# Flamingo block: the product that normalises the first attention's probabilities moved from VectorE to GpSimd

### What does this kernel compute?

```python
h_q = (x @ w_q.T).reshape(b, lq, H, DH)      # x: rmsnorm of the layernorm
h_k = (key_value_states @ w_k.T).reshape(b, lk, H, DH)
h_v = (key_value_states @ w_v.T).reshape(b, lk, H, DH)
score = jnp.einsum('bqhd,bkhd->bhqk', h_q, h_k) + position_bias[None]
score = jnp.where(m, score, -jnp.inf)
score = jax.nn.softmax(score, axis=-1)
score = jnp.where(m, score, 0.0)
attn = jnp.einsum('bhqk,bkhd->bqhd', score, h_v).reshape(b, lq, H * DH)
out = attn @ w_out.T
```

### What does the change do?

VectorE keeps the reciprocal and the product with `rowany` (8 values per row and head, now `reciprocals`). The product of the probabilities with them is done on GpSimd, as one 128x512 product per half with the sums broadcast along the keys, in place, at four points of GpSimd's order of splits: after `o 1` (head 0), `v 1` (head 1), `v 3` (head 2) and `k 4` (head 3). The semaphores are the same; GpSimd now waits for `s_rsum` and raises `s_prob`.

```diff
--- before.py
+++ after.py
@@ -445,6 +445,9 @@
 SPLITS = [("q", 1), ("k", 1), ("o", 0), ("o", 1), ("q", 2), ("v", 0), ("k", 2), ("v", 1), ("q", 3), ("v", 2), ("k", 3),
           ("v", 3), ("q", GH), ("k", GH), ("o", 2), ("o", 3)]
 N_SP = len(SPLITS)
+
+
+NORMALIZED_AFTER = [("o", 1), ("v", 1), ("v", 3), ("k", GH)]
 N_NF = GH * NLEV
 
 
@@ -591,10 +594,20 @@
             pool.sem_inc(s_whi, N_SP)
             pool.sem_inc(s_wlo, N_SP)
             with pool.Fori(0, GROUPS) as g:
+                def normalize(h):
+                    for j in range(2):
+                        part = prob[:, h % 2, half(j)].rearrange("p (b k) -> p b k", b=QUAD)
+                        sums = rsum[:, h % 2, QUAD * j:QUAD * (j + 1)]
+                        pool.wait_ge(s_rsum, nth(4 * GH, g, 4 * h + 2 * j + 1))
+                        pool.tensor_tensor(part, part, sums.unsqueeze(2).broadcast_to([P, QUAD, S]),
+                                           ALU.mult).then_inc(s_prob, 1)
+
                 for n, (m, i) in enumerate(SPLITS):
                     if n < GH:
                         load_nf4(g, n)
                     split(g, m, i)
+                    if (m, i) in NORMALIZED_AFTER:
+                        normalize(NORMALIZED_AFTER.index((m, i)))
 
         @block.scalar
         def _(act):
@@ -745,18 +758,13 @@
                         dve.tensor_reduce(nmax[:, h % 2, QUAD * j:QUAD * (j + 1)], part, AX.X, ALU.max,
                                           negate=True).then_inc(s_max, 1)
 
-                def normalize(h):
+                def reciprocals(h):
                     for j in range(2):
                         sums = rsum[:, h % 2, QUAD * j:QUAD * (j + 1)]
                         dve.wait_ge(s_exp, nth(2 * GH, g, 2 * h + j))
                         dve.reciprocal(sums, sums).then_inc(s_rsum, 1)
                         dve.wait_ge(s_rsum, nth(4 * GH, g, 4 * h + 2 * j))
                         dve.tensor_tensor(sums, sums, M.rowany[:, QUAD * j:QUAD * (j + 1)], ALU.mult).then_inc(s_rsum, 1)
-                        dve.wait_ge(s_rsum, nth(4 * GH, g, 4 * h + 2 * j + 1))
-                        for b in range(QUAD * j, QUAD * (j + 1)):
-                            last = dve.tensor_scalar(prob[:, h % 2, tile(b)], prob[:, h % 2, tile(b)],
-                                                     rsum[:, h % 2, b:b + 1], None, ALU.mult)
-                        last.then_inc(s_prob, 1)
 
                 def attn_low(h):
                     for j in range(2):
@@ -775,19 +783,19 @@
                 bias_and_max(0)
                 nf4_begin(0)
                 nf4_levels(2)
-                normalize(0)
+                reciprocals(0)
                 nf4_levels(20)
                 for h in (1, 2, 3):
                     if h > 1:
                         bias_and_max(h - 1)
-                        normalize(h - 1)
+                        reciprocals(h - 1)
                     nf4_levels(6 if h == 2 else 5)
                     attn_low(h - 1)
                     nf4_levels(2)
                 bias_and_max(3)
                 for t in range(4):
                     add_out(0, t)
-                normalize(3)
+                reciprocals(3)
                 for t in range(4, NB):
                     add_out(0, t)
                     nf4_levels(1 if t < NB - 1 else 4)
```

### What does the profiler show before the change?

How to read it: one execution, slowest core, us unless ns; L and a number is a source line. 1 busy time by engine, 2 the same in 40 slices (tenths; PEclk the granted TensorE clock), 3 DMA queues, 4 the chain that set the end, 5 groups by cost and what they waited for, 6 DMA issues and landing times. The chain is left out here.

```text
span 1611.1 us, 25958 instructions
## 1 busy us (share of the span) xinstructions
PE 1498.7 (93%) x7452; PEld 1232.2 (76%) x7484; DVE 1193.7 (74%) x2342; ACT 838.8 (52%) x1949; POOL 449.8 (28%) x425
## 2 busy tenths in 40 slices
PE   4879999999999999999999996999988999699999
PEld 3657887878878888878788885888767788477777
DVE  7588788798888888887997977222554886878843
ACT  5276475575665664764755754231324897133221
POOL 4322332333143243223332420000015554033300
PEclk8899999999999999999999997999999999899999
DMA  4411310301212112103003103120003442133201
GB/s 166 175 38 41 99 46 20 111 33 61 70 52 77 41 46 85 54 25 111 33 27 104 39 7 111 59 76 1 1 9 105 101 97 62 42 112 101 64 14 40
DMA packets 72637, 102.91 MB, mean 64 GB/s; under 512 B 13648, under 2 KB 39632, under 8 KB 72528
## 3 DMA queue, kind: packets, MB, share of 16 engines
q1 hardware_dynamic: 63920, 84.73, 17.0%
q0 software_dynamic: 2560, 8.39, 1.8%
q10 hardware_dynamic: 6080, 8.98, 1.5%
HBM read 86.15 MB, written 13.83 MB: 62 GB/s over the span
## 5 line engine op out<-in xcount | busy, mean ns | idle before, releaser
L202 DVE SCALAR_TENSOR_TENSOR ncode<-nsign,ncode 128x512 f32<-128x512 bf16 (+1 forms) x462 | 373.5, 808 | 60.7 <-ACT nsign L640 29.8
L640 ACT ACTIVATE nsign<-nnorm 128x512 bf16<-128x512 f32 x480 | 285.2, 626 | 69.2 <-DVE ncode L202 62.1
L1624 PE MATMUL pj<-xT_hi,wT_hi 128*128 128x512 f32 x352 | 142.6, 405 | 15.2 <-DVE wT_lo L1528 7.9
L582 POOL CAST qk_hi<-raw_qk 128x512 fp32r<-128x512 f32 x64 | 47.9, 748 | 383.7 <-PE pj L818 369.7
L1626 PE MATMUL pj<-xT_hi,wT_lo 128*128 128x512 f32 x352 | 139.6, 396 | 0.0
L1625 PE MATMUL pj<-xT_lo,wT_hi 128*128 128x512 f32 x352 | 139.1, 395 | 0.0
L648 ACT ACTIVATE prob<-prob,nmax 128x128 f32<-128x128 f32 x256 | 99.3, 389 | 52.1 <-DVE nmax L745 52.1
L816 PE MATMUL pj<-cT_hi,qk_hi 128*128 128x512 f32 x264 | 111.0, 420 | 0.2 <-ACT V L612 0.2
L771 DVE SCALAR_TENSOR_TENSOR acc<-pj,tg,acc 128x512 f32<-128x512 f32 x128 | 93.3, 745 | 21.7 <-PE pj L818 21.7
L816 PE MATMUL pj<-v_hi,cT_hi 128*128 128x512 f32 x256 | 102.7, 401 | 6.5 <-ACT V L612 6.5
L816 PE MATMUL pj<-xT_hi,qk_hi 128*128 128x512 f32 x264 | 105.1, 398 | 2.5 <-POOLq L592 1.8
(11 more groups left out here) (216 smaller groups left out, 3598.3 us busy)
## 6 DMA issues: line engine op xcount, KB each, us to landing
raw_qk<-in_wqk SPq DMA_DIRECT2D x32, 512.0 KB, 4.3
nraw<-in_nf_src POOLq DMA_DIRECT2D x32, 256.0 KB, 4.1
raw_o<-in_wo SPq DMA_DIRECT2D x32, 256.0 KB, 2.7
raw_v<-in_wv SPq DMA_DIRECT2D x32, 256.0 KB, 4.1
nf_dq<-nraw ACTq DMA_DIRECT2D x32, 256.0 KB, 2.2
raw<-nf_dq SPq DMA_DIRECT2D x32, 256.0 KB, 3.2
raw_first<-in_gq SPq DMA_DIRECT2D x18, 256.0 KB, 2.7
k1d_hi<-k_dram SPq DMA_DIRECT2D x32, 128.0 KB, 2.8
```

The costliest lines, as they stand in the source:

```text
L202: return dve.scalar_tensor_tensor(code, sign, float(NF4_CODE[k + 1]), code, op0=ALU.min, op1=ALU.max)
L582: pool.tensor_copy(dst, src).then_inc(s_whi, 1)
L640: act.activation(nsign[:, k % 4, :], nnorm[:, c % 2, :], ACT.Sign, bias=-nf4_threshold(lev)).then_inc(s_nsign, 1)
L1624: pe.matmul(bank, hi, M.xT_hi[:, k, half(j)], start=(k == 0), stop=False)
```

### How long did it take before?

| | us |
|---|---|
| time, median of 3 runs | 1613.89 (1612.61 to 1617.62) |
| profiled execution: span from first to last instruction | 1611.1 |
| TensorE (PE) busy | 1498.7 (93%) |
| VectorE (DVE) busy | 1193.7 (74%) |
| ScalarE (ACT) busy | 838.8 (52%) |
| GpSimd (POOL) busy | 449.8 (28%) |

### What was expected?

TensorE was taken to bound the first attention, losing 16.1 us waiting for normalised probabilities; 8 groups x 1.45 = 11.6 us would go, giving 1602.5 us, with a range of 1597 to 1611.

### Did it help?

Faster: a run takes 0.71% less time than it did.

| | before, us | after, us |
|---|---|---|
| time, median (lowest to highest), 4 runs each | 1615.76 (1612.61 to 1618.63) | 1604.47 (1603.86 to 1605.09) |
| ratio after to before | | 0.9929, 95% interval 0.9911 to 0.9947 |
| VectorE busy | 1193.7 | 1171.5 |
| GpSimd busy | 449.8 | 539.6 |

The change is 11.3 us faster. In the profiled executions the span falls by 7.8 us only (1611.1 to 1603.3): TensorE finishes the first attention 10.9 us earlier, and the rest of the program, which the change does not touch, takes 3.1 us longer (counted from head 3's transposes in the last group it took 655.7 to 659.7 us over the eight kernels of this document, so this is taken as spread). From the page of the kernel after: the span, the busy times, the largest new group (busy us, mean ns, idle before it), and the queue that loads instructions (packets, MB).

The account below looks back on a forecast made before the run.

Parts of the forecast that it names:

- the side: Whole kernel: faster, with chance 0.79, against 0.14 for within 0.3% and 0.07 for slower.
- the collision: First attention, head 1: VectorE's first four products coincide with GpSimd's 1.30 us weight split, taking 2.27 us; reordering removes this.
- the other heads have slack: First attention: heads 0, 2 and 3 have slack; the delayed query-weight split ends near 358, needed by TensorE at 364.8.
- The price of the product: First attention: a GpSimd product takes 1.04 us, as in the second; about 0.35 of head 1's 1.81 us wait remains per group.
- saved VectorE work counts only through the wait: First attention: VectorE's saved work counts only as far as it shortens TensorE's 16.1 us wait for normalised probabilities.
- The slower outcome: First attention: 64 GpSimd products hold VectorE's operations, head 1's bias and maximum too; 1.5 us late per group, 1626 us; chance 0.07.

### Why was the prediction right in time and wrong in its sum?

**The time and the side were right.** Predicted were 1602.5 us and a range of 1597 to 1611; measured were 1604.47 us, 11.3 us below the kernel before.

**The main cause.** In the first attention GpSimd no longer splits weights while head 1's probabilities are normalised, so TensorE no longer sits through the double wait of about 2 us in each group, and its clock no longer falls behind that wait. With the order alone put right, and every product left on VectorE, the kernel took 1607.71 us against 1614.72 before, 7.0 us less; the change itself gained 11.3 us. The clock is the larger part of what is recovered: with the old order, and TensorE only kept at work with matmuls that nobody uses while it waits, the kernel took 1607.32 us, 7.4 us less, though the probabilities came as late as ever, and the granted clock, averaged over the timed executions, rose from 0.9735 to 0.9786. That the products run on GpSimd is not the cause: with everything on VectorE, the order put right and VectorE's program and products shortened, the kernel took 1599.80 us against 1617.96. Where the gain beyond the order's 7 us comes from was not separated.

**That head 1's wait comes from the collision, and goes with the order: right.** The prediction said that VectorE's first four products for head 1 run into GpSimd's weight split, and that this goes once the split comes behind them. The four products that took 2.27 us beside GpSimd's split took 0.88 us with the order alone put right. What it did not see is that the second half was held by the next split as well: the small product with `rowany` ahead of it took 1.06 us, and 0.16 with the order put right. Head 1's waits fell by 10.7 us over the 8 groups; 11.6 had been worked out. The page "SBUF — State Buffer" of the Trainium skill, in Who interferes with whom, says that VectorE's tensor_scalar, where it runs in a two-port mode, and GpSimd exclude each other for a whole instruction; the trace agrees, with single products of 0.28 us that took up to 1.42; which mode they run in no run here shows.

**That the other heads have slack: wrong for head 2, and this is the step that failed.** The prediction said that heads 0, 2 and 3 have slack, and looked at whether TensorE gets its next weights in time, which it does. For head 2 the trace before showed the opposite: its second four products ended 0.06 us before TensorE took them, in every group, against 7 us or more for both halves of head 3 and 15 or more for head 0. So when TensorE was no longer held at head 1 and came to head 2's scores 1.5 us sooner, VectorE had to come sooner too, and it did not, although its products were gone. The splits that were pushed behind head 1's products follow one another without a break, and VectorE's four NF4 levels beside them (steps of its rounding of the next layer's weights) take 5.35 us instead of 3.30. That this comes with the order, and not with the products on GpSimd, two runs show: with the order alone put right these levels took 5.29 us, and with the old order and the products of heads 0, 2 and 3 moved at most 3.30. Head 2's bias comes 1.6 us later against the scores, and TensorE waits 1.07 us for head 2 in every group. This gave back 8.5 us, so that the waits for probabilities fell only from 16.1 to 14.0 us.

**The price of the product: mis-sized for one half.** 1.04 us was taken from the second attention and holds for the first half of each head. The second half takes 1.51 us in heads 1 and 2 and 1.42 in head 0, where VectorE is at work again on its levels by then, and 1.04 us in head 3. For head 1, 0.35 us of waiting had been worked out; it was 0.4 to 0.6 in every group behind the first.

**That saved VectorE work counts only through the wait: right as a rule, but one effect was not seen.** VectorE's busy time fell by 22.2 us only, although 78.9 us of products went: its levels took 403.0 us where they had taken 373.5. The slower outcome that the prediction held possible, GpSimd's products holding VectorE's bias and maximum, did not come: these still take 0.68 and 0.69 us each. Three quarters of the products moved, head 1 left, gave 2.9 us. Head 1 alone moved gave 3.5 us (with an interval that includes no change), not the full gain, since VectorE came 2.2 us late to head 1 in 4 groups of the profiled execution, and TensorE again waited 2.8 us there, with the low clock behind it. What helps against that is not the relief of head 0: with heads 1, 2 and 3 moved the kernel had the whole gain, ratio 0.9931 against the change's 0.9929. In the three kernels with the whole gain or more VectorE's idle 1.0 us at the start of each group is gone, and the instruction queue moved 20 packets instead of 56; so it is with heads 0, 2 and 3 moved, which had no such gain. The page "Runtime: NRT & Kernel Launch" of the Trainium skill, in Instruction fetch mechanics, says that a taken branch to a page of instructions that is no longer held waits for it to be loaded; the packets and the idle time at the top of VectorE's loop agree. Whether the lost idle time or the 6 to 30 us of VectorE busy time that those kernels save beside it keeps VectorE from being late was not separated.

**What the prediction left out: the clock.** It priced the wait by its own length. Behind it TensorE ran at the 1.2 GHz level for 3 to 4 us in 5 of 8 groups (a granted clock of 0.57 over 4 us, against 1.00 after the change; the same 12 matmuls took 4.43 us and then 2.88), 1.55 us each. This gain of 7.75 us and the 8.5 us given back in head 2 nearly cancel; that 11.6 us were worked out and 11.3 measured is luck, since the two missing terms had opposite signs. Both were in reach: the slow matmuls and head 2's 0.06 us stood in the trace before the change.

**A misread length.** A group of four heads was said to last about 107 us; in the trace, from the second on, it lasts 110 to 112. Nothing in the forecast hangs on it.

### What carries over to other kernels?

Price a wait of the busiest engine by what follows it too: look in the trace for matmuls that start further apart behind it. When a wait goes, look for the next place where that engine is served just in time: what it gains can be lost again there. Where two engines hold each other up, try to change only the order, with a wait, before moving work; here that kept the work on the faster engine. And when a burst of work is shifted, follow it to the engine that it will now run against.

### What did the runs show of the hardware that was not expected?

- Behind the double waits of head 1 (1.8 to 2.4 us in sum) TensorE's granted clock fell in 5 of 8 groups of the kernel before; in the other 3 it stayed at its higher level. The page "TensorE: Matmul & The Clock Gate" of the Trainium skill, in Part 1: The HAM clock gate, says that the clock has two levels and follows how busy TensorE has been; matmuls 0.43 and 0.23 us apart agree with the two levels.
- In the four kernels in which VectorE executed 2278 or more instructions, it sat idle for 1.0 us at the top of 7 of 8 iterations of its loop, and the queue that loads instructions moved 56 packets; in the four with 2198 or fewer the idle time was gone and the packets were 20.
- A 128x512 product on GpSimd took 1.04 us with VectorE idle, and 1.42 to 1.52 us beside VectorE's NF4 levels.
- Beside a split of GpSimd of 1.27 us, VectorE's 128x4 product with `rowany` took 1.06 us, and 0.16 us without one.
